# One transformer layer on one core: the first group's score products dealt out over four projection chunks, and the value products moved ahead of the second pair of heads in every step

## The chip, the cores and the metric

The kernel runs on one core of one Trainium2 chip. The metric is the device time of one execution in microseconds (us), as the median of several runs. A core has five engines that run their own instruction streams and wait for each other by semaphores: PE (TensorE, matrix products into PSUM), DVE (VectorE), ACT (ScalarE), POOL (GpSimd) and SP (SyncE, which issues most DMAs). PSUM has eight banks of 128 x 512 fp32; here a bank is the unit that a product fills and that DVE or ACT must have read before PE fills it again.

## The reference

```python
x = input                                   # (4, 1024, 256) fp32
xn = layernorm(x)
q, k, v = xn @ q_w, xn @ k_w, xn @ v_w      # 16 heads of 16 columns
s = q k^T / 4 - slope[h] * |i - j|, causal
x = x + (softmax(s) @ v) @ o_w
y = layernorm(x)
e = argmax(y @ centroids.T); alpha = sigmoid(y . centroids[e])
x = x + y + alpha * ffn_e(layernorm(y) * ln_g[e] + ln_b[e])    # 8 experts, 256 -> 1024 -> 256, relu
```

## The kernel before, in words

The program has three stretches. **Projections:** the 4096 tokens go through in eight chunks of 512 (`chunk(b, f)`, numbered k = 0 to 7 here). In a chunk DVE normalises the next chunk's rows, PE makes eight fp32 products for q and k (four PSUM banks 2 to 5, index i), turns the next chunk's rows with eight transposes, and makes eight products for v. ACT copies each q or k bank out as bf16 (`parts`, first part); DVE takes the residual of it from the bank, rounds that to a second bf16 part (a cast), POOL subtracts to get a third; SP stores the three parts to DRAM, and loads them back by groups in another layout (`load_group`: 13 DMAs).

**Attention:** 16 groups (n), each one batch and four heads. A group walks over 12 steps (s) of `STEPS`, blocks of 128 keys by up to 512 queries, narrower on the diagonal: 512, 384, 256, 128 columns for steps 0 to 3, 512 for steps 4 to 8, 384, 256, 128 for steps 9 to 11. In a step of group n PE makes, in a fixed order written out in `group`:

- `exp_scores(.., p)`, two score products for one pair of heads p into banks 2p and 2p+1. ACT takes the exponential of each pair, POOL zeroes what lies above the diagonal. Called E0 (pair 0) and E1 (pair 1) here.
- `score_chunk(n + 1, .., h)`, four score products (h = 0 to 3) of the **next** group, of which DVE takes row maxima only (`maximum`): called C0 to C3. They go to a ring of three banks, `RING = (7, 4, 5)`, in the order of `ring_jobs`; a product waits until the bank's earlier content has been read. Their widths by step (`CHUNKS`) are 512, 256, 384, 128, 384, 256, then 512 for steps 6 to 10, and 128 for step 11. Some other products (turning the maxima, the outputs, the later stages) take turns in the same ring between steps.
- `values(..)`, the value products of the step two earlier, four heads side by side in bank 6: called V. After steps 3 and 11 of a group (a half), ACT copies bank 6 out (`copy_o`, in ACT's order behind both exponentials of steps 5 and 1), and the next half's first V, in step 6 or step 2, waits for that copy (`o_sb_s`).

Groups 4 to 15 carry other work besides: odd ones the norm and routing of a chunk (`two`, `four`), even ones its output projection (`one`, `three`).

The maxima of group 0 have no group before them. They are made by 48 score products into banks 0 to 3, twelve of them inside chunk 7 and 36 after it, each product waiting until DVE has read the bank. Then group 0 starts.

**Experts:** the tokens, sorted by expert, go through 39 tiles. The change does not touch this.

The order in which each engine meets its work is the order in which the code is written. Nothing else schedules it.

Of the kernel before, what the change touches and what calls it, by code (L numbers as in the profile page):

```python
# [45 lines left out]
KS, KE = 99, 102  # L46

# [152 lines left out]
def layer_kernel(nc, x, wq, wk, wv, wo, cent, ln_g, ln_b, w1, b1, w2, b2,  # L200
# [9 lines left out]
    with ctx:  # L210
# [227 lines left out]
        def chunks_of(eng, body):  # L438

            body(0, 0, False)  # L440
            body(0, 1, False)
            with eng.Fori(1, B - 1) as b:
                body(b, 0, False)
                body(b, 1, False)
            body(B - 1, 0, False)
            body(B - 1, 1, True)
# [104 lines left out]
        def _(sp):  # L551
# [36 lines left out]
            def chunk(b, f):  # L588
# [4 lines left out]
                if (b, f) == (1, 0):  # L593
# [8 lines left out]

            for b in range(B):
                for f in range(2):
                    chunk(b, f)
            load_group(1, 1)
            for f in range(2):
                sp.wait_ge(parts_out[f], 64 * B)
# [48 lines left out]
            put_maxima(0, 0, 0)  # L657
# [28 lines left out]
        def _(pool):  # L686
# [21 lines left out]
            inv_std(0, 1, stats, var_s, rstd_s)  # L708

            def chunk(b, f, last):  # L710
                if not last:
                    inv_std(1 - f, 2 * b + f + 2, stats, var_s, rstd_s)
                for i in range(4):
                    k = 8 * b + 4 * f + i + 1
                    pool.wait_ge(part2_s, k)
# [3 lines left out]
            chunks_of(pool, chunk)  # L719


# [24 lines left out]

            pool.wait_ge(v_sb, 2 * CH)
            group_values(0, 0)
            maxima_parts(0, 0)
            maxima_parts(0, 1)  # L750
# [130 lines left out]
        def _(act):  # L881
# [7 lines left out]
            copy_xt(1, 0)  # L889
            def chunk(b, f, last):  # L890
                for i in range(4):
                    act.wait_ge(qk_ready, 8 * b + 4 * f + i + 1)
                    after(act, parts_out[f], 64 * b)

                    act.activation(parts[:, f, i, 0:HALF], ps[:, 2 + i, :], ACT.Copy,
                                   scale=HD ** -0.5 if i < 2 else 1.0).then_inc(part1_s, 1)
                if not last:
                    copy_xt(2 * b + f + 2, 1 - f)
                for w in range(2):
                    act.wait_ge(v_ready, 4 * b + 2 * f + w + 1)  # L900

                    dst = va[:, bass.ds(b * G * KT * 64, G * KT * 64)].rearrange("p (g k c) -> p k g c", g=G, k=KT)
                    k0 = 4 * f + 2 * w
                    for k in range(2):
                        last_copy = act.copy(dst[:, k0 + k],
                                             ps[:, 6 + w, k * D:(k + 1) * D].rearrange("p (g c) -> p g c", g=G))
                    last_copy.then_inc(v_sb, 1)

            chunks_of(act, chunk)
            act.wait_ge(tab_ready, 1)  # L910
            act.copy(tabT[:, :], ps[:, 6, 0:TABS]).then_inc(tab_sb, 1)


# [79 lines left out]
            copy_mt(0, 0)  # L993
# [75 lines left out]
        def _(dve):  # L1069
            def norm_stats(src, f, k, s_stats):  # L1070

                for t in range(TC):
                    last = dve.bn_stats(st6[:, f, t], src[:, f, t])
                last.then_inc(s_stats, 1)
                wait_apart(dve, s_stats, 2 * k - 1)
                for t in range(TC):
                    last = dve.bn_aggr(mv[:, f, t], st6[:, f, t])
                last.then_inc(s_stats, 1)

            def normalise(dst, src, f, k, s_rstd, s_out):  # L1080
                dve.wait_ge(s_rstd, k)
                for t in range(TC):
                    last = dve.tensor_scalar(dst(t), src[:, f, t], mv[:, f, t, 0:1], rstd[:, f, t:t + 1],  # L1083
                                             ALU.subtract, ALU.mult)
                last.then_inc(s_out, 1)


            def layer_norm(b, f, k):
                dve.wait_ge(x_got[f], 16 * b + 16)
                norm_stats(x_in, f, k, stats)  # L1090
                normalise(lambda t: xn[:, f, t], x_in, f, k, rstd_s, xn_s)

            layer_norm(0, 0, 1)
# [37 lines left out]
            def chunk(b, f, last):  # L1131
                if not last:
                    layer_norm(b + f, 1 - f, 2 * b + f + 2)
                for i in range(4):
                    k = 8 * b + 4 * f + i + 1
                    p1 = parts[:, f, i, 0:HALF]
                    if last:
                        for c in range(DC):
                            maximum(0, i // 2, (2 * i + c) % HG)
                    dve.wait_ge(part1_s, k)  # L1140
# [655 lines left out]
```

## Time and profile before

| | us |
|---|---|
| median of 3 runs | 983.94 (983.84 to 986.07) |
| the profiled execution, its own time | 983.94 |
| its span, first to last instruction | 981.8 |
| PE busy | 915.3 (93% of the span) |
| DVE busy | 646.4 (66%) |
| ACT busy | 516.4 (53%) |
| POOL busy | 446.1 (45%) |

The profiled execution took as long as the median run, and 2.1 us of it lie outside the span. PE's busy time counts a matrix product until its modelled end, so neighbouring products overlap, and a busy PE may still be waiting a little between two of them.

### The profile page before, as it was taken

To read this page: it belongs to the slowest core of one execution; us is meant where nothing else is said; L and a number is where in the kernel's file an instruction comes from. 1 tells how busy PE (TensorE), PEld (TensorE's weight loads), DVE (VectorE), ACT (ScalarE), POOL (GpSimd) and SP (SyncE) were. 2 spreads that over 40 slices of the span, in tenths; PEclk is the share of its full clock that TensorE was granted. 3 is DMA by queue.
4 is the path that set the end of the run, shared out by engine and by line. 5 is a ranking of instruction groups with operands and counts; after the bars stand their busy time and mean duration, and the time that the engine had idled before them with its cause. 6 is when DMAs were issued, how large, how long until landed. Compare 5 with 4: busy or idle time off the path is not lost.

```text
span 981.8 us, 19306 instructions
## 1 busy us (share of the span) xinstructions
PE 915.3 (93%) x6105; PEld 553.3 (56%) x6106; DVE 646.4 (66%) x2086; ACT 516.4 (53%) x869; POOL 446.1 (45%) x755
## 2 busy tenths in 40 slices
PE   5999899999999999999999999973999999999996
PEld 3665333333343444433444434353999999999995
DVE  5667988888888788888888887155334434444342
ACT  2444166676756666667567566824344344443440
POOL 4544223322248676666585776861122232232321
PEclk9999789999999999999999999985999999999998
DMA  7783654225650753456428505754812111111100
GB/s 231 178 257 139 130 67 57 44 35 67 89 65 21 114 67 57 76 68 89 79 32 132 67 19 134 286 144 109 295 47 64 39 44 57 47 56 34 44 25 0
DMA packets 68011, 88.53 MB, mean 90 GB/s; under 512 B 9899, under 2 KB 52254, under 8 KB 67746
## 3 DMA queue, kind: packets, MB, share of 16 engines
q1 hardware_dynamic: 62948, 75.04, 37.2%
q0 software_dynamic: 4992, 12.61, 4.3%
q8 instruction: 36, 0.59, 0.3%
q14 instruction: 35, 0.29, 0.1%
HBM read 63.88 MB, written 26.10 MB: 92 GB/s over the span
## 4 chain that ended last, share of the span: by engine, by line
PE 82%; DVE 12%; issue 2%; ACT 1%; DMA 1%; POOL 1%; POOLq 0%; DVEq 0%; ACTq 0%
PE ps L1711 14%; PE ps L1721 14%; PE ps L1478 13%; PE ps L1406 13%; PE ps L1459 10%; PE ps L1418 6%; DVE ps L1105 5%; PE ps L1351 5%; PE ps L1519 3%; PE ps L1435 3%; DVE mx L1108 3%; DVE st L1173 1%; DVE arena L1167 1%; DVE mx L1105 1%; ACT arena L986 1%
## 5 line engine op out<-in xcount | busy, mean ns | idle before, releaser
L986 ACT ACTIVATE arena<-ps 128x1024 f32<-128x1024 f32 (+3 forms) x384 | 295.9, 813 | 127.1 <-PE ps L1459 125.2
L1105 DVE CUSTOM_DVE_ANT_0 ps<-ps,maskF 128x512 f32<-128x512 f32 (+3 forms) x512 | 240.3, 514 | 40.4 <-PE ps L1406 36.6
L1406 PE MATMUL ps<-arena 99*128 99x512 bf16 (+3 forms) x768 | 233.6, 338 | 19.7 <-DVE mx L1105 11.3
L1406 PEld LDWEIGHTS ps<-arena 99*128 99x128 bf16 x768 | 73.5, 97 | 211.8 <-DVE mx L1105 87.7
L1459 PE MATMUL ps<-arena 102*128 102x512 bf16 (+3 forms) x768 | 190.3, 329 | 1.0 <-DVE mx L1105 0.7
L1108 DVE TENSOR_REDUCE mx<-ps 128x1 f32<-128x512 f32 x256 | 164.4, 685 | 27.9 <-PE ps L1406 26.0
L1478 PE MATMUL ps<-arena 128*32 128x512 f32 (+3 forms) x1536 | 163.7, 498 | 0.0
L795 POOL TENSOR_SCALAR_AFFINE_SELECT arena<-arena 128x512 f32<-128x512 f32 x128 | 81.3, 635 | 152.4 <-ACT arena L986 151.4
L1711 PEld LDWEIGHTS ps<-arena 128*128 128x128 f32 x1248 | 146.9, 194 | 3.5 <-issue 1.6
L1711 PE MATMUL ps<-arena 128*128 128x128 f32 x1248 | 147.2, 277 | 1.2 <-DVE arena L1313 1.2
L1721 PE MATMUL ps<-arena 128*128 x624 | 141.3, 380 | 0.0
L1042 ACT ACTIVATE arena<-ps,tabT 128x128 f32<-128x128 f32 x156 | 44.5, 368 | 161.5 <-PE ps L1711 161.5
L858 POOL DMA_INDIRECT arena<-packed_tokens,ids x39 | 40.2, 1031 | 195.2 <-DVE arena L1341 184.2
L1721 PEld LDWEIGHTS ps<-arena 128*128 128x128 f32 x624 | 115.5, 190 | 14.2 <-issue 0.2
L1321 DVE TENSOR_SCALAR arena<-ps,tabT 128x128 f32<-128x128 f32 x156 | 43.9, 344 | 106.7 <-PE ps L1711 106.7
L1459 PEld LDWEIGHTS ps<-arena 102*128 102x128 bf16 x768 | 69.0, 98 | 37.4 <-ACT arena L986 6.9
L1351 PE MATMUL ps<-identF,arena 128*128 128x128 f32 x398 | 62.9, 281 | 20.0 <-DVE arena L1083 9.7
L1050 ACT COPY arena<-arena 128x2048 f32 x39 | 74.0, 1899 | 10.9 <-SPq L673 9.0
L1105 DVE DVE_READ_ACCUMULATOR2_ANT mx<- 128x1 f32 x512 | 71.8, 140 | 0.0
L1351 PEld LDWEIGHTS ps<-identF,arena 128*128 128x128 f32 x398 | 48.9, 144 | 29.3 <-issue 20.4
L1478 PEld LDWEIGHTS ps<-arena 128*32 128x32 f32 x1536 | 30.3, 108 | 57.4 <-issue 40.6
L1418 PE MATMUL ps<-arena 128*128 128x512 f32 x128 | 58.8, 605 | 0.8 <-ACT arena L887 0.8
(154 smaller groups left out, 871.6 us busy)
## 6 DMA issues: line engine op xcount, KB each, us to landing
arena<-qk_parts SPq DMA_DIRECT2D x192, 128.0 KB
arena<-in_L_ffn_w_dram SPq DMA_DIRECT2D x16, 1024.0 KB, 10.9
qk_parts<-arena SPq DMA_DIRECT2D x32, 384.0 KB, 2.6
packed_tokens<-arena SPq DMA_DIRECT2D x8, 1026.0 KB, 7.9
arena<-in_L_attn_x_dram SPq DMA_DIRECT2D x16, 512.0 KB, 5.2
arena<-mrows SPq DMA_DIRECT2D x96, 4.0 KB, 1.8
b2r<-in_L_ffn_b_dram SPq DMA_DIRECT2D x1, 1024.0 KB
arena<-packed_tokens,ids POOLq DMA_INDIRECT x39, 3.4
```

The source lines that it names most:

```text
L795: pool.affine_select(out=block_cols, in_=block_cols, pattern=[[0, HG], [1, P]], compare_op=ALU.is_ge, fill=0.0, base=0, channel_multiplier ...
L986: act.activation(probs[s % 3][:, 2 * p:2 * p + 2, c:], ps[:, 2 * p:2 * p + 2, c:], ACT.Exp).then_inc(exp_s, 1)
L1050: act.copy(first[:, u], w_cols[:, bass.ds(e * EACH, DC * F)]).then_inc(first_s, 1)
L1105: dve.tensor_tensor_reduce(src, src, maskF[:, HALF - w:], 1.0, LOW, ALU.add, ALU.max, dst).then_inc(max_s, 1)
L1108: dve.tensor_reduce(dst, src, AX, ALU.max).then_inc(max_s, 1)
L1351: return pe.transpose(dst, src, identF[0:rows, 0:rows])
L1406: pe.matmul(ps[:, score_bank(n, s, h), 0:chunk_cols(s)], q_aug[u][0:KS, t // 4, h, (t % 4) * P:(t % 4 + 1) * P], k_aug[u][0:KS, h, c * HAL ...
L1418: mm = pe.matmul(ps[:, 2 + i, :], wqkv[:, i // 2, c, m:m + P], xnT[:, f, c], start=(c == 0), stop=(c == DC - 1))
L1459: mm = pe.matmul(ps[:, h, c:], k_aug[u][0:KE, h, kt * P:(kt + 1) * P], q_aug[u][0:KE, half, h, c:], start=True, stop=not (s in DIAG and st ...
L1478: mm = pe.matmul(ps[32 * h:32 * h + 32, 6, c:], v_grp[u][:, kt, h, :], probs[s % 3][:, h, c:], start=(kt == 0), stop=(s in (3, NS - 1)))
L1711: mm = pe.matmul(ps[:, 1 + b // 4, b % 4 * P:(b % 4 + 1) * P], first[:, u, c * F + b * P:c * F + (b + 1) * P], eT[:, u, c], start=(c == 0) ...
L1721: mm = pe.matmul(ps[:, 5 + u, 0:D], hT[:, b], w_cols[:, bass.ds(e * EACH + (DC * F + b * D), D)], start=(b == 0), stop=(b == FC - 1))
```

## The change

It has two parts. In the first, the projections are written out chunk by chunk (no loop), and the 48 score products and maxima of group 0 are dealt out twelve to a chunk over chunks 4 to 7. To make room, the cast to the second part moves from DVE to ACT, the transposes move behind the first half of v, and from chunk 4 on DVE's norm work is cut into rows between the maxima. SP loads group 1 and puts down group 0's first maxima during chunks 5 and 6. In the second part, V moves in every step from between C2 and C3 to a place ahead of E1.

```diff
+EARLY = 4
+EACH_CHUNK = 48 // (CH - EARLY)
...
@@ score_bank
     if n == 0:
-        return h % 2 if s < 3 else h
+        i = (4 * s + h) % EACH_CHUNK
+        return i % 2 + (2 if i >= 8 else 0)
...
@@ scalar: chunk
+                def second_part(i):
+                    act.wait_ge(resid_s, 4 * k + i + 1)
+                    act.copy(parts[:, f, i, HALF:2 * HALF], resid[:, i % 2]).then_inc(part2_s, 1)
...
+                first_part(1)
+                second_part(0)
+                first_part(2)
+                second_part(1)
...
@@ vector: chunk
-                    dve.wait_ge(resid_s, k)
-                    dve.tensor_copy(parts[:, f, i, HALF:2 * HALF], resid[:, i % 2]).then_inc(part2_s, 1)
...
+                for i in range(4):
+                    maxima(2 * i)
+                    maxima(2 * i + 1)
+                    residual_part(k, i)
+                    if k < CH - 1:
+                        normalise(k + 1, (i,))
+                for i in range(4):
+                    maxima(8 + i)
+                    if k < CH - 2:
+                        row_sums(k + 2, (i,))
...
@@ tensor: group
                     if not is_last:
                         score_chunk(n + 1, nxt, s, 0)
                         score_chunk(n + 1, nxt, s, 1)
+                    if s >= 2 or n > 0:
+                        values(*behind)
                     exp_scores(n, u, s, 1)
+                    if n == s == 0:
+                        pe.wait_ge(v_sb, 2 * CH)
                     if not is_last:
                         score_chunk(n + 1, nxt, s, 2)
-                    if s >= 2 or n > 0:
-                        values(*behind)
                     if not is_last:
                         score_chunk(n + 1, nxt, s, 3)
...
@@ tensor
-            for s in range(3, NS):
-                for h in range(HG):
-                    score_chunk(0, 0, s, h)
-                if s == 6:
-                    turn_maxima(0, 0)
...
+                def early_scores(at):
+                    if k < EARLY:
+                        return
...
+                    if at in (8, 9):
+                        pe.wait_ge(resid_s, 4 * k + at - 7)
+                    elif at >= 2:
+                        pe.wait_ge(max_s, first + at - 1)
+                    score_chunk(0, 0, (first + at) // HG, (first + at) % HG)
```

The first place is PE's order from the last half of v in chunk 7 to the start of group 0. L1435 is a v product, L1406 a score product of group 0 (C), L1351 the transpose of the expert tables, L1450 the transpose of the maxima, L1459 group 0's first E0. Before:

```order
L1435 MATMUL ps<-arena 128x256 x2
L1406 MATMUL ps<-arena 128x384 [waits max_s]
L1351 MATMUL ps<-identF,tabs 128x112 [waits tabs_in,v_sb,resid_s]
L1406 MATMUL ps<-arena 128x128 [waits max_s] x4
L1406 MATMUL ps<-arena 128x384 [waits max_s] x4
L1406 MATMUL ps<-arena 128x256 [waits max_s] x4
L1406 MATMUL ps<-arena 128x512 [waits max_s] x4
L1450 MATMUL ps<-identB,mparts 48x128 [waits mparts_s]
L1406 MATMUL ps<-arena 128x512 [waits max_s] x16
L1406 MATMUL ps<-arena 128x128 [waits max_s] x4
L1459 MATMUL ps<-arena 128x512 [waits m_in0,aug_in1,tab_sb,max_s]
```

The same place now; a v product is L1678, a score product of group 0 L1437, E0 L1458:

```order
L1678 MATMUL ps<-arena 128x256 [waits v_sb]
L1678 MATMUL ps<-arena 128x256
L1437 MATMUL ps<-arena 128x128 [waits max_s]
L1678 MATMUL ps<-arena 128x256 x2
L1437 MATMUL ps<-arena 128x128 [waits max_s]
L1458 MATMUL ps<-arena 128x512 [waits aug_in1,max_s,m_in0,resid_s]
```

The 36 products that stood alone between the last projection and E0 are gone from there; they now stand one by one between the products of chunks 4 to 7.

The second place is PE's order in steps 5 and 6 of group 1. L1459 is E, L1406 is C, L1478 is V. Before:

```order
L1459 MATMUL ps<-arena 128x512 [waits exp_s]
L1459 MATMUL ps<-arena 128x512
L1406 MATMUL ps<-arena 128x256 [waits max_s] x2
L1459 MATMUL ps<-arena 128x512 [waits exp_s]
L1459 MATMUL ps<-arena 128x512
L1406 MATMUL ps<-arena 128x256 [waits ot_sb]
L1478 MATMUL ps<-arena 32x128 [waits causal_s]
L1478 MATMUL ps<-arena 32x128 x3
L1406 MATMUL ps<-arena 128x256 [waits max_s]
```

```order
L1406 MATMUL ps<-arena 128x512 [waits max_s]
L1478 MATMUL ps<-arena 32x512 [waits exp_s,o_sb_s]
L1478 MATMUL ps<-arena 32x512 x3
L1406 MATMUL ps<-arena 128x512 [waits max_s]
```

And now (E is L1458, C is L1437, V is L1477), the two steps on end:

```order
L1437 MATMUL ps<-arena 128x256 [waits max_s] x2
L1477 MATMUL ps<-arena 32x128 [waits causal_s]
L1477 MATMUL ps<-arena 32x128 x3
L1458 MATMUL ps<-arena 128x512 [waits exp_s]
L1458 MATMUL ps<-arena 128x512
L1437 MATMUL ps<-arena 128x256 [waits ot_sb]
L1437 MATMUL ps<-arena 128x256 [waits max_s]
L1458 MATMUL ps<-arena 128x512 [waits exp_s]
L1458 MATMUL ps<-arena 128x512
L1437 MATMUL ps<-arena 128x512 [waits max_s] x2
L1477 MATMUL ps<-arena 32x512 [waits exp_s,o_sb_s]
L1477 MATMUL ps<-arena 32x512 x3
```

V has moved up past E1 and C2: C2 and C3 now stand side by side, and only E0 lies between them and the next step's C0 and C1.

## Rows read from the trace of the kernel before

**Rows 1.** The page: busy tenths, granted clock in 40 slices, the chain by engine.

```profile
PE   5999899999999999999999999973999999999996
...
PEclk9999789999999999999999999985999999999998
...
PE 82%; DVE 12%; issue 2%; ACT 1%; DMA 1%; POOL 1%; POOLq 0%; DVEq 0%; ACTq 0%
```

**Rows 2.** Stretches: busy us (instructions) of each engine, granted clock, DMA share, GB/s.

```profile
58.90:70.09 11.19, 11.19 (x41) 6.91 (x41) 9.31 (x23) 4.65 (x10) 5.43 (x6) 1.00 0.61 208
...
108.00:123.81 15.81, 13.24 (x29) 2.88 (x29) 15.78 (x47) 0.26 (x1) 0.44 (x3) 0.59 0.66 77
123.81:131.40 7.59, 7.59 (x26) 3.37 (x27) 5.20 (x19) 4.52 (x6) 2.37 (x7) 0.50 0.02 4
131.40:155.19 23.79, 23.12 (x167) 8.29 (x165) 20.61 (x63) 15.40 (x22) 6.04 (x13) 1.00 0.55 69
...
214.58:244.28 29.70, 28.60 (x204) 10.65 (x204) 26.07 (x83) 20.46 (x30) 9.02 (x21) 1.00 0.45 55
276.88:310.89 34.01, 32.46 (x237) 13.32 (x236) 28.50 (x90) 21.80 (x33) 21.29 (x36) 1.00 0.38 49
310.89:343.37 32.48, 31.36 (x225) 13.18 (x223) 27.04 (x91) 21.59 (x34) 21.76 (x45) 1.00 0.61 100
```

**Rows 3.** The timeline from 93 us, chunk 7: start, us, engine, line, what.

```profile
93.18 0.38 PE L1406 MATMUL ps<-arena 99*128 99x512 bf16 x1
...
94.26 0.38 PE L1406 MATMUL ps<-arena 99*128 99x512 bf16 x1
```

**Rows 4.** The timeline at 123 us: group 0's first E0.

```profile
123.81 0.61 PE L1459 MATMUL ps<-arena 102*128 102x512 bf16 x1 [0.72 <-DVE mx L1105]
```

**Rows 5.** Lines by shape, chunk 4 (58.9 to 70.1 us): busy us, mean ns.

```profile
L1146 DVE CAST arena<-arena 128x512 bf16<-128x512 f32 x4 | 3.1, 773 | 0.1
...
L895 ACT ACTIVATE arena<-ps 128x512 bf16<-128x512 f32 x4 | 2.4, 597 | 4.3 <-PE ps L1418 4.3
...
L1351 PE MATMUL ps<-identF,arena 128*128 128x128 f32 x8 | 1.0, 273 | 0.0
```

**Rows 6.** The timeline of group 2: steps 2 to 3, and step 11.

```profile
221.45 0.34 PE L1406 MATMUL ps<-arena 99*128 99x384 bf16 x1
...
221.85 0.28 PE L1459 MATMUL ps<-arena 102*128 102x128 bf16 x2
...
222.51 0.23 PE L1406 MATMUL ps<-arena 99*128 99x128 bf16 x1 [0.38 <-DVE mx L1105]
...
242.63 0.28 PE L1459 MATMUL ps<-arena 102*128 102x128 bf16 x2
...
243.27 0.23 PE L1406 MATMUL ps<-arena 99*128 99x128 bf16 x1 [0.36 <-DVE mx L1108]
```

**Rows 7.** The timeline of group 2, steps 5 to 7.

```profile
227.47 0.43 PE L1478 MATMUL ps<-arena 128*32 128x128 f32 x8
...
227.83 0.28 PE L1406 MATMUL ps<-arena 99*128 99x256 bf16 x1
...
228.63 0.59 ACT L924 COPY arena<-ps 128x512 f32<-128x512 f32 x1
...
228.81 0.60 PE L1459 MATMUL ps<-arena 102*128 102x512 bf16 x2
...
229.25 0.38 PE L1406 MATMUL ps<-arena 99*128 99x512 bf16 x1
...
229.56 1.06 PE L1478 MATMUL ps<-arena 128*32 128x512 f32 x8
...
230.56 0.39 PE L1406 MATMUL ps<-arena 99*128 99x512 bf16 x1
...
230.98 0.69 DVE L1108 TENSOR_REDUCE mx<-ps 128x1 f32<-128x512 f32 x1 [0.30 <-PE ps L1406]
...
231.73 0.10 PEld L1406 LDWEIGHTS ps<-arena 99*128 99x128 bf16 x1 [0.36 <-DVE mx L1108]
```

More of the change, by code:

```diff
@@ L436, in wait_apart, with chunks_of @@
                 eng.sem_inc(apart, 1)
[L438 to L446, printed above, removed]
+        def chunks_of(body):
+            for k in range(CH):
+                body(k, k // 2, k % 2)
         def groups_of(body):
@@ L601, in chunk @@
                                  parts[:, f, i].rearrange("p (a t) -> p a t", a=3)).then_inc(parts_out[f], 16)
[L603 to L608, printed above, removed]
+                    if k == CH - 2 and i == 1:
+                        put_maxima(0, 0, 0)
+                if k == CH - 3:
+                    load_group(1, 1)
             def put_maxima(n, u, half):
@@ L655, in group @@
                     load_weights(0)
-            put_maxima(0, 0, 0)
+            for b in range(B):
+                for f in range(2):
+                    chunk(b, f)
+            for f in range(2):
+                sp.wait_ge(parts_out[f], 64 * B)
             groups_of(group)
@@ L887, in copy_xt @@
                     act.copy(xnT[:, f, c], ps[:, c, :]).then_inc(xt_sb, 1)
[L889 to L911, printed above, removed]
             def copy_mt(n, half):
@@ L1129, in step_maxima @@
                     dve.tensor_tensor(mx[:, 3], mx[:, 1], mx[:, 2], ALU.max).then_inc(comb_s, 1)
-            def chunk(b, f, last):
-                if not last:
-                    layer_norm(b + f, 1 - f, 2 * b + f + 2)
-                for i in range(4):
[L1135 to L1140, printed above, removed]
-                    after(dve, part3_s, k - 2)
-                    dve.scalar_tensor_tensor(out=resid[:, i % 2], in0=ps[:, 2 + i, :],
-                                             scalar=HD ** -0.5 if i < 2 else 1.0, in1=p1,
-                                             op0=ALU.mult, op1=ALU.subtract).then_inc(resid_s, 1)
-                    dve.wait_ge(resid_s, k)
-                    dve.tensor_copy(parts[:, f, i, HALF:2 * HALF], resid[:, i % 2]).then_inc(part2_s, 1)
@@ L1148, in _, with residual_part @@
-            chunks_of(dve, chunk)
-            for s in range(2, NS):
-                step_maxima(0, s)
+            def residual_part(k, i):
+                f, at = k % 2, 4 * k + i
+                dve.wait_ge(part1_s, at + 1)
+                after(dve, part3_s, at - 1)
+                dve.scalar_tensor_tensor(out=resid[:, i % 2], in0=ps[:, 2 + i, :],
+                                         scalar=HD ** -0.5 if i < 2 else 1.0, in1=parts[:, f, i, 0:HALF],
+                                         op0=ALU.mult, op1=ALU.subtract).then_inc(resid_s, 1)
@@ L1153, in _ @@
+            row_sums(0)
+            normalise(0)
+            chunks_of(chunk)
+            dve.wait_ge(max_s, 48)
+            dve.tensor_tensor(mx[:, 3], mx[:, 1], mx[:, 2], ALU.max).then_inc(comb_s, 1)
             dve.wait_ge(fill, 1)
@@ L1664, in _ @@
+            chunks_of(chunk)
+            pe.wait_ge(resid_s, 4 * CH)
             groups_of(group)
```

191 lines of the change are left out of this document (123 added, 68 removed).

## The prediction

> **What bounds the kernel now.** I read the page first. PE is busy in nearly every slice, and the chain that ended last runs over PE for 82% of the span and over DVE for 12% [rows 1]. So I follow PE, and ask where it waits. The table of stretches shows three regimes [rows 2]. A projection chunk takes 11.19 us, and PE is busy for all of it: PE is the bound. From 108.0 to 123.8 us DVE is busy 15.78 of 15.81 us, PE has 29 products and its granted clock falls: there the 36 stand-alone score products of group 0 wait for DVE to read their banks. At the end of it PE idles 0.72 us for DVE's last maximum and starts group 0's first E0 at 123.81 [rows 4]. Then come the groups. A group without side work (1 to 3) takes 29.70 us, with DVE busy 26.07 of it and ACT 20.46; an odd later one takes 34.01 and an even one 32.48 [rows 2]. PE's busy time hides small waits here, so I went to the timeline of group 2. C2 of step 3 could have started behind E1's two 128-column products, at 221.85 + 0.11 = 221.96, and started at 222.51: 0.55 us of wait for DVE. C2 of step 11 could have started at 242.74 and started at 243.27: 0.53 [rows 6]. These waits belong to the ring of three banks: C2 takes the bank of the last step's C3. So the second part has a target of about 1.1 us a group, plus some 0.15 of smaller ones by my reading.
>
> **First part.** It removes the DVE-bound stretch. Chunk 4 starts at 58.90 [rows 2] and E0 at 123.81 [rows 4]: 64.9 us before. Now PE does there four chunks of 11.19, less the eight transposes that the last chunk lacks (1.0 us busy with its tail [rows 5], so 0.9; 43.9 in all), and the 48 score products. A chunk's remaining 10.3 us are eight products of 512 columns and eight of 256, so 0.86 for one of 512. In chunk 7, where they already alternate, one such product and one score product recur every 94.26 - 93.18 = 1.08 us [rows 3], so a 512-column score product costs 0.215 or little more, and a narrower one in proportion to its columns: 0.16, 0.11, 0.055. For four heads, six blocks of 512 and two each of 384, 256, 128 come to 4 x 1.94 = 7.8. Two small transposes with their switches add 0.5. PE's work is 52.2 us, so E0 can start at 111.1, plus about 0.9 for the last maximum behind the last product: 112.0, and the gain is 11.8.
>
> Is PE still the bound there? DVE: 48 maxima cost it less than a plain group's 26.07 [rows 2], so 6.5 a chunk; its own work in chunk 4 is 9.31 less the four casts that leave, 3.1 [rows 5], so 6.2. Together 12.7 against PE's 13: just below it, and in lockstep, since two banks alternate. A slip of 0.3 a chunk would cost 1.2 in all, and if DVE were the bound throughout about 3. ACT takes the casts; no row shows it doing one, and its nearest is the 0.597 us of the first part [rows 5]: 4 x 0.6 on top of 4.65 makes 7.0 of 13. What that delays is POOL's subtraction behind it and then DVE's residual two further on; 0 to 0.3 us a chunk, 0 to 2.4 over eight, of which I take 0.3 in all. SP's extra DMAs stand earlier (13 loads of group 1, three of the maxima), behind stores that nobody waits for until group loads; DMA share is 0.61 there [rows 2], cost 0. Gain so far 11.5, with 9 and 13 as ends.
>
> The granted clock was 0.59 in that stretch and 0.50 for the first 7.59 us of group 0 [rows 2], the lower level, 1.2 GHz, after PE had streamed little. With the stretch gone PE goes from full chunks into group 0. Group 0 took 7.59 + 23.79 = 31.4 us [rows 2]; at the full level it should take a plain 29.7 less the value products of two steps and a turn of outputs that it lacks (1.1 and 0.4): 28.2 to 29.2. I take 2.5 of gain, 0 if the clock falls anyway, 3.2 at most. First part: 14 us, ends 9 and 16.
>
> **Second part.** V is the same work. Both switches between V and its neighbours stay, now C1 to V and V to E1. What changes is which products lie between a ring product and the one that needs its bank. How long a bank is taken: a 512-column product at 230.56, its maximum, and the next product in the bank at 231.73: 1.17 us. A 384-column one: 221.45 to 222.51, 1.06 [rows 6, 7]. For 256 columns I continue that line to 0.9.
>
> The ring has three banks, so C1 of a step takes C2's bank of the step before. Before, between these two stood C2, V, C3, E0 and C0, over 2 us. Now only C2, C3, E0 and C0 stand between. In full steps that is five products, 1.08 us, against 1.17: a wait of 0.09 where none was. Where the next step's E0 and C0 are narrow it is more. Into step 2: 0.22 + 0.22 + 0.16 = 0.60 against 0.9, wait 0.3. Into step 3: 0.32 + 0.11 + 0.055 = 0.49 against 1.06, 0.57. Into step 8: 0.09. Into step 10: 0.43 + 0.22 + 0.215 = 0.87, 0.30. Into step 11: 0.43 + 0.11 + 0.055 = 0.60, 0.57. Into steps 5, 7 and 9 another product has a turn in the ring, and C1 takes C3's bank; since C3's maximum now queues behind C2's, it ends 0.42 later (0.63 of DVE less the 0.215 between the products). Into step 7: 0.215 + 0.27 + 0.43 + 0.215 = 1.13 against 1.59, 0.46. Into step 9: 0.215 + 0.43 + 0.32 + 0.215 = 1.18 against 1.59, 0.41. Into step 5: 0.16 + 0.43 + 0.43 + 0.11 = 1.13 against 1.06 + 0.32, 0.25. Sum 2.95 us a plain group.
>
> V itself meets a second wait. In step 6 V needs ACT's copy of bank 6, which stands behind the exponential of step 5's E1. Before, the copy ended at 228.63 + 0.59 = 229.22 and V started at 229.56, 0.3 to spare [rows 7]. Now E1 of step 5 comes later by V of step 5, 227.83 - 227.47 = 0.36 and a switch of 0.1 [rows 7]; and V comes earlier by E1 and C2 of step 6 (228.81 to 229.25 is E1 alone, then 0.215 [rows 7]), 0.65 together. 0.46 + 0.65 - 0.3 = 0.8 us of wait. In step 2, by the same reckoning with narrower products, 0.4. What queues behind V on PE is now E1, C2 and C3, so ACT's next exponential is late too. Together 1.2 a group.
>
> Gone: the 0.55 and 0.53 of C2 and the small ones, 1.2 in all. Net 2.95 + 1.2 - 1.2 = 2.95 us a plain group. Groups with side work have more products between steps (odd ones cover step 2 and the copy's waits, even ones step 8 and 10) but also more turns in the ring, which bring the 0.42. From both sides I take 2.0 and 3.5, and 3.0 as value, nearest the plain group. Fifteen groups have ring products: 45 us, ends 30 and 52. Group 15 has only the copy's waits, under 1 us, left in the ends.
>
> **The sum.** 983.9 - 14 + 45 = 1015 us. The profiled execution is the median run itself, 983.94, so nothing has to be carried over.
>
> **The rivals.** *The order is neutral or helps*: if DVE kept ahead so that the banks came free sooner than my 1.17, the new waits would vanish and 1.2 a group come back: 984 - 14 - 0 to 18, 952 to 970. For it: DVE has 3.6 us idle in a plain group [rows 2]. Against it: the 1.17 was read where DVE had idled 0.30 us before that maximum [rows 7], so there is no queue in it to shorten. It decides if the turnaround is under about 0.7 us. 0.12.
>
> *Only the copy's waits come*, the ring's being made up by a later wait of the same length: 984 - 14 + 16 x 1.2 = 989. 0.07. It would need waits that overlap; the ring's and the copy's stand one after the other on PE.
>
> *The clock falls in the groups.* PE would idle oftener, and in the stretch with waits of this kind the clock fell to 0.59 [rows 2]. Each 7.6 us at the lower level cost group 0 about 2.5 us, so a fifth of the group phase (100 us) there adds 33: about 1048. Against it: every stretch of groups from 131.40 on held 1.00, its waits included [rows 2]. 0.06. The Trainium skill (TensorE: Matmul & The Clock Gate, A second HAM failure mode: psum-queue depth-cycling) tells of a kernel whose clock swung between the levels because cycling through PSUM banks left PE idle briefly between products. By that rule the groups would lose time beyond the waits; so far the trace does not agree, since the ring's waits stood at a granted 1.00 [rows 2].
>
> *The first part fails*: DVE, in lockstep with PE in chunks 4 to 7, keeps the stretch at its old length. 984 + 45 = 1029. The 12.7 against 13 speaks against it, narrowly. 0.05.
>
> **How the numbers follow.** The forecast has 0.70: 1015, its own ends 998 (30 and 16) to 1027 (52 and 9). The range 988 to 1029 takes in the copy alone and the failing first part; outside it lie the helpful order and the clock, 0.18. About 0.3% is what a measurement of this kernel can tell from no change: faster 0.13 (the helpful order and a thin edge of the copy alone), same 0.03 (another edge of it), slower 0.84.
>
> **What the profile will show.** E0 of group 0 at 112 us and the clock at 1.00 there. Plain groups of 32.7 instead of 29.7. C1, not C2, waiting for DVE; V of steps 2 and 6 waiting for ACT's copy of bank 6. I am wrong if plain groups stay under 30.5, if V starts in step 6 without a wait, or if chunks 4 to 7 take over 14.5 us each.

## The result, and the profile after

The changed kernel takes 1021.01 us (median of 4 runs, 1018.52 to 1023.24) against 985.01 us for the kernel before in the same comparison (983.84 to 986.18): a ratio of 1.0365, 95% interval 1.0338 to 1.0392. It is 36 us slower, where the prediction had 31 (1015 from 984). Two of its four runs, at a mean granted clock of 0.975, took 1022.22 and 1023.24 us, the other two, at 0.98, 1018.52 and 1019.81; the profiled one is the first.

In the profiled execution the span is 1020.5 us, 38.7 over that of before. The page, with the rows that answer to [rows 1]: busy tenths and granted clock in 40 slices, and the chain by engine.

```profile
PE   5999999899998998998999999985699999999996
...
PEclk9999899999999999999999999996699999999998
...
PE 69%; DVE 18%; POOL 4%; issue 3%; ACT 2%; DMA 2%; POOLq 0%; DVEq 0%; ACTq 0%
```

DVE holds 18% of the chain in place of 12%: what grew most is time in which PE waits for DVE. POOL holds 4% in place of 1%; a wait of PE for it comes below, with the second part alone. The stretches show where. They answer to [rows 2] (chunk 4, the last chunk, group 0, a plain group, an odd one and an even one; busy us of PE, PEld, DVE, ACT, POOL, then granted clock, DMA share, GB/s):

```profile
59.60:74.07 14.47, 13.68 (x53) 7.29 (x52) 12.84 (x41) 6.79 (x14) 5.91 (x6) 1.00 0.70 242
102.59:115.21 12.62, 12.62 (x46) 6.98 (x46) 9.32 (x19) 5.84 (x13) 4.58 (x4) 1.00 0.45 155
115.21:149.53 34.32, 31.26 (x192) 11.44 (x191) 25.64 (x81) 20.20 (x29) 8.25 (x20) 0.90 0.42 64
149.53:181.98 32.45, 29.57 (x205) 10.75 (x203) 25.96 (x83) 20.48 (x30) 8.99 (x21) 1.00 0.41 51
...
282.57:319.50 36.93, 33.42 (x236) 13.55 (x235) 28.01 (x88) 21.51 (x33) 20.89 (x36) 1.00 0.35 45
319.50:355.54 36.04, 32.65 (x225) 13.35 (x223) 27.47 (x93) 22.20 (x35) 21.95 (x45) 1.00 0.58 90
```

E0 of group 0 starts at 115.21 in place of 123.81 (-8.6). Group 0 is 34.32 long in place of 31.38 (+2.9). A plain group takes 32.45 in place of 29.70, with the same DVE and ACT busy time; groups 1 to 14 together, from start to start, 41.1 more. Group 15 takes 2.2 more and the rest 1.1 more. That is the 38.7.

Group 0 first. The timeline at its start answers to [rows 4] (start, us, engine, line, what, and in brackets the idle time before it and what ended it):

```profile
115.21 0.38 PE L1458 MATMUL ps<-arena 102*128 102x512 bf16 x1
...
117.39 0.70 DVE L1121 CUSTOM_DVE_ANT_0 ps<-ps,maskF 128x512 f32<-128x512 f32 x1 [1.32 <-DMA qk_parts<-arena]
...
118.20 0.39 PE L1437 MATMUL ps<-arena 99*128 99x512 bf16 x1 [1.25 <-DVE mx L1121]
```

VectorE stops at a wait that stands ahead of its group loop: all stores of `parts` must have landed. Before, nearly 16 us of stand-alone score products lay between the last projection and this wait. Now the last store of chunk 7 is still under way, and C3 of step 0 waits behind it.

Then a plain group. The timeline of group 2, steps 2 and 3, and V of step 6, answers to [rows 6] and [rows 7]:

```profile
187.21 0.75 PE L1437 MATMUL ps<-arena 99*128 99x384 bf16 x2
...
187.67 0.58 ACT L902 COPY arena<-ps 128x512 f32<-128x512 f32 x1
...
188.35 1.07 PE L1477 MATMUL ps<-arena 128*32 128x512 f32 x8 [0.39 <-issue]
...
190.02 0.22 PE L1437 MATMUL ps<-arena 99*128 99x128 bf16 x1
...
190.63 0.23 PE L1437 MATMUL ps<-arena 99*128 99x128 bf16 x1 [0.39 <-DVE mx L1121]
...
197.37 0.58 ACT L902 COPY arena<-ps 128x512 f32<-128x512 f32 x1
...
198.00 1.07 PE L1477 MATMUL ps<-arena 128*32 128x512 f32 x8 [0.50 <-ACT arena L902]
```

C0 and C1 of step 2 take 0.75 us together where two such products back to back take 0.49: 0.26 of wait. C1 of step 3 could follow C0's 128 columns at 190.08 and starts at 190.63: 0.55. V of step 2 starts 0.10 behind the end of ScalarE's copy (187.67 + 0.58 = 188.25), and V of step 6 0.05 behind it (197.95). Read so, product by product (start less the end of the product ahead, means of groups 1 to 3), the waits that moved are, in us:

| | step: before, after (predicted for after) |
|---|---|
| C1 | 2: 0, 0.26 (0.30); 3: 0, 0.55 (0.57); 5: 0, 0.23 (0.25); 7: 0.03, 0.38 (0.46); 8: 0, 0.15 (0.09); 9: 0, 0.35 (0.41); 10: 0, 0.30 (0.30); 11: 0.08, 0.56 (0.57) |
| V | 2: 0.10, 0.57 (0.4 more); 6: 0.10, 0.67 (0.8 more) |
| C2 | 3: 0.54, 0; 10: 0.08, 0; 11: 0.52, 0 |

(0.10 of it stands ahead of every V, in every step.) C1 has 2.67 more, V 1.03 more and C2 1.13 less; 2.57 of the 2.75 us by which a plain group grew. Most of the rest is the product that turns the maxima, between steps 0 and 1: it now waits 0.2 longer.

Chunks 4 to 7 are the last place. The timeline of chunk 4:

```profile
60.54 1.41 DVE L1092 BATCH_NORM_STATS2 st<-arena 128x6 f32<-128x256 f32 x4 [3.66 <-DMA arena<-in_L_attn_x_dram]
...
71.11 1.06 PE L1384 MATMUL ps<-identF,arena 128*128 128x128 f32 x8 [0.50 <-DVE arena L1106]
```

VectorE starts the chunk 3.66 us late, behind the load of chunk 5's x; and the transposes wait for the last normalised rows, here 0.50 us. How late the load lands differs between executions of the same code: the stop is 3.66 to 4.80 us in the profiles with this order of loads, and chunk 4 14.47 to 15.55 us long where its code is unchanged.

### The profile page after: what moved, and what is told of

It reads as the page before. It is cut to its first block, busy times and chain, and to the rows that moved or that the text cites. A ratio compares the mean times of both kernels' runs of the same rounds, so it can differ in the third digit from the quotient of the medians.

```text
span 1020.5 us, 19180 instructions
## 1 busy us (share of the span) xinstructions
PE 926.5 (91%) x6105; PEld 555.3 (54%) x6106; DVE 633.7 (62%) x2054; ACT 535.8 (53%) x901; POOL 446.0 (44%) x755
## 4 chain that ended last, share of the span: by engine, by line
PE 69%; DVE 18%; POOL 4%; issue 3%; ACT 2%; DMA 2%; POOLq 0%; DVEq 0%; ACTq 0%
PE ps L1760 14%; PE ps L1477 13%; PE ps L1770 13%; PE ps L1458 9%; PE ps L1437 9%; DVE ps L1121 7%; DVE mx L1124 6%; PE ps L1691 3%; PE ps L1508 3%; PE ps L1384 2%; DMA arena<-in_L_attn_x_dram 1%; PE ps L1678 1%; POOL arena L499 1%; DVE mx L1121 1%; DVE arena L1106 1%
## 5 line engine op out<-in xcount | busy, mean ns | idle before, releaser
L964 ACT ACTIVATE arena<-ps 128x1024 f32<-128x1024 f32 (+3 forms) x384 | 308.2, 812 | 203.8 <-PE ps L1458 202.4
L1437 PE MATMUL ps<-arena 99*128 99x512 bf16 (+3 forms) x768 | 216.4, 330 | 33.0 <-DVE mx L1121 13.4
L1458 PE MATMUL ps<-arena 102*128 102x512 bf16 (+3 forms) x768 | 191.9, 331 | 0.1
L1477 PE MATMUL ps<-arena 128*32 128x512 f32 (+3 forms) x1536 | 164.5, 500 | 7.2 <-ACT arena L902 3.6
L1437 PEld LDWEIGHTS ps<-arena 99*128 99x128 bf16 x768 | 73.7, 98 | 142.5 <-DVE mx L1121 60.3
L1458 PEld LDWEIGHTS ps<-arena 102*128 102x128 bf16 x768 | 55.6, 98 | 135.7 <-ACT arena L964 69.0
L1691 PE MATMUL ps<-arena 128*128 128x512 f32 x128 | 63.1, 615 | 0.8 <-ACT arena L890 0.8
L712 POOL TENSOR_TENSOR arena<-arena 128x512 bf16<-128x512 f32 x32 | 36.8, 1157 | 45.2 <-ACT arena L980 45.2
```

What stands on the lines that cost most here:

```text
L964: act.activation(probs[s % 3][:, 2 * p:2 * p + 2, c:], ps[:, 2 * p:2 * p + 2, c:], ACT.Exp).then_inc(exp_s, 1)
L1437: pe.matmul(ps[:, score_bank(n, s, h), 0:chunk_cols(s)], q_aug[u][0:KS, t // 4, h, (t % 4) * P:(t % 4 + 1) * P], k_aug[u][0:KS, h, c * HAL ...
L1458: mm = pe.matmul(ps[:, h, c:], k_aug[u][0:KE, h, kt * P:(kt + 1) * P], q_aug[u][0:KE, half, h, c:], start=True, stop=not (s in DIAG and st ...
L1477: mm = pe.matmul(ps[32 * h:32 * h + 32, 6, c:], v_grp[u][:, kt, h, :], probs[s % 3][:, h, c:], start=(kt == 0), stop=(s in (3, NS - 1)))
L1691: mm = pe.matmul(ps[:, 2 + i, :], wqkv[:, i // 2, c, m:m + P], xnT[:, f, c], start=(c == 0), stop=(c == DC - 1))
```

## The experiments

My theory was that each wait is real and local: the ring of three banks at C1, ScalarE's copy at V, and in the first part the stores and VectorE's order. The main rivals were that the order of V costs TensorE time by itself, and that the groups are slow only because the first part brings the engines into them in another phase.

**The first part alone.** V goes back between C2 and C3.

```diff
-                    if s >= 2 or n > 0:
-                        values(*behind)
                     exp_scores(n, u, s, 1)
...
                         score_chunk(n + 1, nxt, s, 2)
+                    if s >= 2 or n > 0:
+                        values(*behind)
```

> First part alone: the changed kernel with a step's value products back between C2 and C3. My theory (the first part gains what group 0's start shows, the second part costs the rest): E0 of group 0 at 115.2 us as in the changed kernel, plain groups back at 29.7 us, so 8.6 us less at the start, about 1.3 us back in group 0 where VectorE waits for chunk 7's stores, and a time 6 to 9 us below the kernel before (976 to 979). If the step of my prediction holds (14 us, with group 0 at full clock): 971. Rival, that the first part loses in group 0 what it gains ahead of it: 983 to 987.

Measured: 975.56 us against 985.42, ratio 0.9908 (0.9894 to 0.9922), 9.9 us faster and just below the 976 to 979 expected. Its stretches (chunk 4, group 0, a plain group):

```profile
60.02:75.57 15.55, 13.69 (x53) 7.29 (x52) 12.83 (x41) 6.79 (x14) 5.90 (x6) 1.00 0.70 243
116.71:147.14 30.43, 27.76 (x193) 10.50 (x192) 25.95 (x83) 20.25 (x30) 8.91 (x21) 1.00 0.51 73
147.14:176.84 29.70, 28.60 (x203) 10.66 (x204) 26.08 (x83) 20.46 (x30) 9.02 (x21) 1.00 0.46 56
```

A plain group is that of before to a hundredth. The first part is a gain, of two thirds of the 14 us predicted, and the groups' phase does not depend on it.

**The second part alone.** In the kernel before, V moves ahead of E1.

```diff
+                    if s >= 2 or n > 0:
+                        values(*behind)
                     exp_scores(n, u, s, 1)
                     if not is_last:
                         score_chunk(n + 1, nxt, s, 2)
-                    if s >= 2 or n > 0:
-                        values(*behind)
```

> Second part alone: the kernel before with a step's value products moved ahead of the second pair of E. My theory (the order of the group costs by itself, at C1 behind two score banks' maxima and at V behind ScalarE's copy of bank 6): plain groups at 32.4 us, 2.7 to 2.9 us more in groups 0 to 15, so 43 to 47 us over the kernel before (1028 to 1032). Rival, that the groups are slow because the first part leaves VectorE and ScalarE in another phase at E0 of group 0: under 1010.

Measured: 1029.21 us, ratio 1.0442 (1.0428 to 1.0456), 43.8 slower. Its stretches (a plain group, an even one):

```profile
191.20:223.65 32.45, 29.57 (x205) 10.75 (x203) 25.96 (x83) 20.48 (x30) 8.98 (x21) 1.00 0.39 51
328.72:364.75 36.03, 32.63 (x225) 13.33 (x223) 27.47 (x93) 22.20 (x35) 21.94 (x45) 1.00 0.55 90
```

They are the changed kernel's lengths. The order alone costs what the groups lost, and the phase is ruled out.

One wait in it had not been foreseen. At the end of step 0 PE turns the maxima of a half, and needs their bf16 parts (`mparts`) from GpSimd. PE's waits for these over all groups (us in all, times, longest), in the kernel before and with the second part alone:

```profile
PE ps L1450 <- POOL mparts L741: 1.2, 6, 0.2
```

```profile
PE ps L1450 <- POOL mparts L741: 6.5, 9, 1.1
```

That is 5.3 us more, some 0.9 in each even group from 6 on and 0.6 in group 15. With the first part alone it is 1.2 again. In GpSimd's queue the parts stand behind the mask of the group before's step 11, which waits for the exponential of E1, and E1 now stands behind V; in the even groups two pieces of packing, 1.2 us each, stand there too. That this is the whole cause was not tried by a run of its own.

**ScalarE's copy earlier.** In the changed kernel, the copy of bank 6 stands between the two exponentials of steps 1 and 5.

```diff
                                ACT.Exp).then_inc(exp_s, 1)
-                    if s == 1 and n > 0:
-                        copy_o(n - 1, 1)
-                    if s == 5:
-                        copy_o(n, 0)
+                        if p == 0 and s == 1 and n > 0:
+                            copy_o(n - 1, 1)
+                        if p == 0 and s == 5:
+                            copy_o(n, 0)
```

> The changed kernel, with ScalarE's copy of bank 6 (o_sb) between the two exponentials of steps 1 and 5 in place of behind both. My theory: V of steps 2 and 6 waits for that copy (0.46 and 0.56 us more than V elsewhere), so these waits go, the waits of C1 (2.6 us of a plain group over before) stay, and a plain group is 31.4 to 31.7 us in place of 32.45: 11 to 16 us below the changed kernel (1005 to 1010). Rival, that V of these steps waits for the exponentials or for the order of the engine itself: 1019 to 1023. Rival, that the second exponential, now later by the copy (0.58 us), makes E1 or E0 of the next step wait as long: 1017 to 1023, with the wait named at E.

Measured: 1011.41 us, ratio 1.0272 (1.0258 to 1.0286), 9.6 below the changed kernel. Its stretches (a plain group, an odd one), and its timeline in steps 2 and 3 of group 2:

```profile
147.01:178.43 31.42, 29.44 (x205) 10.72 (x203) 25.96 (x83) 20.38 (x30) 8.98 (x21) 1.00 0.37 53
347.75:385.01 37.26, 34.25 (x253) 14.43 (x252) 28.58 (x89) 21.54 (x33) 24.77 (x43) 1.00 0.37 45
```

```profile
183.01 0.59 ACT L902 COPY arena<-ps 128x512 f32<-128x512 f32 x1 [0.34 <-PE ps L1477]
...
183.65 0.75 PE L1437 MATMUL ps<-arena 99*128 99x384 bf16 x2
...
184.34 1.06 PE L1477 MATMUL ps<-arena 128*32 128x512 f32 x8
...
186.61 0.23 PE L1437 MATMUL ps<-arena 99*128 99x128 bf16 x1 [0.39 <-DVE mx L1121]
```

V of step 2 follows C1 at once, while C1's waits stay (0.75 for two products; 0.39 idle). A plain group loses 1.03 us, as expected. The expectation for the whole was too large: an odd group from 7 on keeps its 37.26, since the projection and the transposes of its side work lie between the steps and had covered the copy already, and even ones lose 0.5. The waits for the copy are shown. By the lengths of the groups they are worth about 9 us of the 44; the 9.6 holds also the clock of group 0, which is 1.00 in this profile and 0.90 in that of the changed kernel.

**Short maxima.** Both orders, with each row maximum over the last 128 columns of a score chunk alone, so that VectorE gives a bank back sooner.

```diff
-                src = ps[:, score_bank(n, s, h), 0:w]
+                src = ps[:, score_bank(n, s, h), w - P:w]
```

> The kernel before, with each row maximum taken over the last 128 columns of its score chunk alone in place of up to 512: a score bank comes free sooner, and nothing else changes. (The maximum only shifts the exponentials; it is no longer that of the whole row.) My theory: the waits of C1 and C2 for VectorE (1.95 us of a plain group) go: plain groups 27.8 to 28.1 us, and with less for VectorE to do ahead of group 0, 945 to 957 in all. Rival, that these waits are TensorE's own change of operation: groups stay at 29.7.

> The changed kernel with the same short maxima. My theory: all waits of C1 go (3.4 us of a plain group), those of V for ScalarE's copy in steps 2 and 6 stay, so plain groups are 29.0 to 29.3 us, about 1.1 us over those of the kernel before with short maxima where the full maxima have 2.75; even groups some 0.5 over, odd groups equal; in all within 6 us of the kernel before with short maxima, where the change as made costs 36. Rival, that the order costs TensorE time by itself: groups 2.5 us or more over those of the kernel before with short maxima, and 25 to 35 us more in all.

Measured: 966.16 us for the order of before (ratio 0.9809, 0.9794 to 0.9824) and 980.76 for the changed one (0.9952, 0.9936 to 0.9967). A plain group in the one and in the other, in two fences:

```profile
180.96:209.27 28.31, 28.15 (x204) 10.84 (x204) 14.83 (x83) 20.30 (x30) 9.03 (x22) 1.00 0.42 59
```

```profile
174.04:203.78 29.74, 28.43 (x205) 10.81 (x203) 14.01 (x83) 20.46 (x30) 9.01 (x22) 1.00 0.42 55
```

The difference of the orders falls from 2.75 to 1.43 us with DVE's busy time nearly halved, and 1.1 of the rest is again V behind the copy; its timeline in the changed order:

```profile
188.36 0.58 ACT L902 COPY arena<-ps 128x512 f32<-128x512 f32 x1
...
188.99 1.06 PE L1477 MATMUL ps<-arena 128*32 128x512 f32 x8 [0.50 <-ACT arena L902]
```

So the ring's waits do hang on the maxima, and the rival (2.5 or more left) falls. My totals missed: both kernels are slower than I wrote, since waits of 0.2 to 0.3 us stay in steps 3 and 11, and the two stand 14.6 us apart, not within 6. The first part's gain is in that: groups 1 to 14 together differ by 19.6 us, where they differ by 41.1 with full maxima. Odd and even groups differ by 0.65 and 2.2 us there. In the even ones V now waits in steps 2 and 6 (0.70 and 0.46 us), where with full maxima one of the two waits was covered by the ring's. The largest wait left in the groups of the changed order is that for GpSimd's parts, which neither expectation had (1.9 us in the order of before):

```profile
PE ps L1447 <- POOL mparts L734: 12.4, 13, 1.8
```

So with the ring's waits gone PE meets GpSimd's queue.

**V as cover.** The first part, VectorE's wait for the stores moved to its first use (below), and V ahead of C2 in steps 3 and 11 alone; then also V between C0 and C1 in step 1. The first of the two, against the first part alone:

```diff
                     exp_scores(n, u, s, 1)
...
+                    if s in (3, NS - 1):
+                        values(*behind)
                     if not is_last:
                         score_chunk(n + 1, nxt, s, 2)
-                    if s >= 2 or n > 0:
+                    if s not in (3, NS - 1) and (s >= 2 or n > 0):
                         values(*behind)
```

> First part with the late wait for the stores, and the value products ahead of C2 in steps 3 and 11 alone, where C2 of the kernel before waits 0.54 and 0.52 us for VectorE's maxima; all other steps have V between C2 and C3. My theory (V is cover: it belongs ahead of the chunk whose bank is late): C2 of these steps no longer waits, C1 of steps 4 and 0 has time enough, plain groups 28.6 to 28.8 us, odd ones 0.5 and even ones 1.0 less: 12 to 15 us below the late wait alone (960 to 963). Rival, that the wait moves on to the next C1 or C3 as it does in the change: 971 to 977.

> The same, and V of step 1 between C0 and C1, where C1 waits 0.54 us in either order since the transposed maxima hold one of three ring banks. My theory: that wait goes too (V of step 1 is 0.42 us, so all but about 0.1 us of it): plain groups 28.1 to 28.3 us, 5 to 7 us below the variant with steps 3 and 11 alone (953 to 957). Rival, that C0 of step 2, with less ahead of it, or V of step 1, earlier, waits instead: no difference.

Measured: 964.77 us (ratio 0.9789, 0.9776 to 0.9803) and 963.13 (0.9782, 0.9769 to 0.9795). The first one's stretches (a plain group, an even one, an odd one) and its timeline in steps 1 to 3 of a plain group and in steps 3 and 4 of an odd one:

```profile
172.07:200.68 28.61, 28.24 (x205) 10.53 (x204) 26.06 (x83) 20.46 (x30) 9.05 (x22) 1.00 0.43 58
361.52:393.38 31.86, 31.55 (x233) 13.60 (x231) 27.25 (x93) 21.63 (x34) 21.50 (x44) 1.00 0.61 102
393.38:428.32 34.94, 33.21 (x252) 14.18 (x251) 28.67 (x89) 21.91 (x33) 25.27 (x44) 1.00 0.38 47
```

```profile
175.79 0.28 PE L1438 MATMUL ps<-arena 99*128 99x256 bf16 x1 [0.37 <-DVE mx L1121]
...
177.14 0.49 PE L1438 MATMUL ps<-arena 99*128 99x384 bf16 x2
...
179.55 0.85 PE L1478 MATMUL ps<-arena 128*32 128x384 f32 x8
...
180.34 0.28 PE L1438 MATMUL ps<-arena 99*128 99x128 bf16 x2
...
403.29 1.40 DVE L1207 BATCH_NORM_STATS2 st<-arena 128x6 f32<-128x256 f32 x4
...
405.00 0.82 PE L1438 MATMUL ps<-arena 99*128 99x384 bf16 x2 [0.71 <-DVE mx L1121]
```

A plain group falls by 1.09 and an even one by 0.9: C2 and C3 of step 3 follow V without a wait (180.34). An odd one does not gain (34.94 beside 34.89): VectorE's row sums of the side work stand behind the first maximum of step 3, and the wait that left C2 returns at C0 of step 4. So the whole, 964.77, missed the 960 to 963 expected. With V in step 1 too, a plain group gains 0.12 more, not 0.4. The timeline of the second variant in steps 1 and 2:

```profile
175.47 0.28 PE L1438 MATMUL ps<-arena 99*128 99x256 bf16 x1
...
176.36 0.75 PE L1438 MATMUL ps<-arena 99*128 99x384 bf16 x2
```

C1 of step 1 no longer stands idle, but C0 and C1 of step 2 take 0.75 in place of 0.49: the wait is met at the next C, as if VectorE's queue were late by a fixed amount in steps 0 to 2 (a reading, not tried further). That expectation failed and its rival held.

**The wait for the stores, moved.** First on the first part alone, then on the changed kernel.

```diff
-            for f in range(2):
-                dve.wait_ge(parts_out[f], 64 * B)
...
             def sum_reciprocals(n, half):
+                if n == half == 0:
+                    for f in range(2):
+                        dve.wait_ge(parts_out[f], 64 * B)
```

> First part alone, and VectorE's wait for chunk 7's stores of qk_parts moved from ahead of group 0's loop to its first use, ahead of the reciprocals of group 0 (step 9). My theory: the wait of VectorE (1.32 us in the changed kernel) and that of C3 in step 0 behind it (1.25 us) go, and the time is 1.0 to 1.5 us below the first part alone. Rival, that this stop of TensorE is what takes the clock to its lower level some 4 us into group 0: group 0 then runs at full clock, and the time is 3 to 5 us below the first part alone. Rival, that TensorE waits elsewhere for the same stores: no difference.

> The changed kernel, with VectorE's wait for chunk 7's stores moved to its first use, ahead of the reciprocals of group 0. My theory: C3 of step 0 no longer waits 1.25 us, group 0 is 31.8 to 32.3 us long (34.32 in the changed kernel, of which 1.2 are this wait and the rest 6.8 us at the lower clock), and the time is 1 to 2 us below that of the changed kernel. Rival, that the wait moves on to the reciprocals and the C behind them: no difference. Open is whether the clock falls again some 4 us into group 0: if it does with this stop gone, the stop is not its cause.

Measured: 975.07 us (ratio 0.9891, 0.9876 to 0.9907) beside 975.56, and 1018.97 (1.0347, 1.0333 to 1.0362) beside 1021.01. The times alone don't resolve a us. The length of group 0 does; in the first and the second:

```profile
116.04:145.30 29.26, 27.75 (x192) 10.48 (x191) 25.94 (x83) 20.26 (x30) 8.92 (x21) 1.00 0.53 75
```

```profile
115.58:146.50 30.92, 28.50 (x192) 10.67 (x191) 25.45 (x81) 20.01 (x29) 8.28 (x20) 1.00 0.49 71
```

Beside 30.43 in the first part alone, 1.17 us go, as the wait had said. Beside the 34.32 of the changed kernel 3.4 go, of which, by difference, 2.2 belong to the clock: the granted 0.90 of that profile (the stretch from 115.21 above) is 1.00 here. It is also 1.00 in the first part alone, which has the same stop of 1.3 us, so the stop by itself does not bring the clock down. What did in that execution stays open.

**Chunks 4 to 6.** On the last variant of V: the next chunk's rows normalised two after each of the first two residuals; chunk 5's x loaded ahead of group 0's loads; and both.

```diff
-                    if k < CH - 1:
-                        normalise(k + 1, (i,))
+                    if k < CH - 1 and i < 2:
+                        normalise(k + 1, (2 * i, 2 * i + 1))
...
-                if b < B - 1:
-                    sp.wait_ge(xn_s, 2 * b + f + 1)
+                k = 2 * b + f
+                if b < B - 1 and k != 3:
+                    sp.wait_ge(xn_s, k + 1)
                     load_x(b + 1, f)
...
                 if k == 2:
+                    sp.wait_ge(xn_s, 4)
+                    load_x(2, 1)
```

> The variant with V moved in steps 1, 3 and 11, and VectorE's normalising of the next chunk's rows in chunks 4 to 6 done two rows after each of the first two residuals, in place of one after each of four. My theory: the transposes of chunks 4 to 6 wait 0.3 to 0.6 us each for the last of these rows, 1.4 us in three; that goes, E0 of group 0 comes 1 to 1.5 us sooner, 961.5 to 962.5 in all. Rival, that VectorE, then later for the maxima, makes C wait instead: chunks 4 to 6 as long as before (15.2, 13.8 and 14.7 us) or longer.

> The variant with V moved in steps 1, 3 and 11, and the load of chunk 5's x issued ahead of group 0's loads in place of behind them and the stores of chunk 2. My theory: VectorE's stop of 3.66 us for that x ends, and chunk 4, 14.5 to 15.6 us in the profiles so far, takes 13.7 to 14.0 as chunk 5 does: 0.8 to 1.5 us sooner at E0, 961.5 to 962.5 in all. Rival, that group 0's loads, now later, hold C of chunk 4: chunk 4 at 15.5 us or more.

> Both of these together. My theory: they add: chunks 4 to 7 in 52.6 to 53.4 us where my prediction had 53.1, in all 960 to 962. Rival: no more than the better of the two.

Measured: 962.90, 962.16 and 960.85 us (the last 0.9752, 0.9738 to 0.9765) beside 963.13. Chunks 4, 5 and 6 took 15.24, 13.78 and 14.73 us in the variant that they start from, 14.74, 13.37 and 14.34 with the rows earlier, and 14.02, 13.78 and 14.74 with the load earlier. With both:

```profile
59.62:73.27 13.65, 13.37 (x54) 7.52 (x52) 10.96 (x33) 6.85 (x14) 5.25 (x5) 1.00 0.57 195
73.27:86.64 13.37, 12.96 (x54) 7.34 (x54) 11.39 (x41) 6.79 (x14) 5.86 (x6) 1.00 0.46 155
86.64:100.98 14.34, 14.30 (x56) 7.89 (x54) 12.18 (x30) 6.89 (x16) 7.06 (x11) 1.00 1.08 182
```

They add: chunk 4 to E0 is 1.3 us shorter with the rows earlier, 1.2 with the load earlier and 2.4 with both, of which the times can tell the sum alone. Of the first, 0.8 is from chunks 5 and 6, whose lengths repeat to a few hundredths; its 0.5 in chunk 4 lies within what that chunk moves between executions. This is the fastest kernel of the study, 24 us below the one before. With chunk 7's 12.6 (the same code as in the changed kernel) chunk 4 to E0 comes to 54.0, so my 52.6 to 53.4 was still about 0.6 short.

## Why the prediction was right on the whole, and where it was off

**Second part: 45 us predicted, 43.8 measured alone** (45.5 by the lengths of its groups). The mechanism was the one described. All eight joints at which C1 was to wait do, each within 0.08 us of its sum, which rested on two turnarounds of a bank read from [rows 6, 7], a third continued from them (0.9 us; the line through the two gives 0.95), and the products between. V waits for the copy in the two steps named; 1.03 us for 1.2, as the copy's wait in step 6 was sized at 0.8 and is 0.57. The plain group came to 2.75 for 2.95.

In the other groups the number is better than the reasons. They were all given 3.0; odd ones lost 2.4 (2.9 in group 5) and even ones 3.1 to 3.6, and that these errors cancel is luck. The prediction had no term for GpSimd's parts of the maxima: 0.9 us in an even group from 6 on, 5.3 in all. Group 15 lost 2.2, for the "under 1 us" given: with the copy earlier it is still 1.5 over before, of which the wait for these parts is 0.6.

**First part: 14 us predicted, 9.9 measured alone.** Stage by stage its profile gives 9.3, inside the interval of the times: chunk 4 to E0 takes 56.7 us in place of 65.1, 8.4 where 11.5 were taken, and group 0 0.95 less, where 2.5 were taken. (Chunk 4 of the kernel before starts with its first product at 58.73; the prediction had 58.90.) Three terms were off.
- PE in chunks 4 to 7: 3.1 us. The sum had 53.1 us from chunk 4 to E0 and 0.3 more for a slip; it takes 56.7 in the first part alone, 55.6 in the changed kernel and 54.0 with both repairs. I had compared DVE's total of 12.7 us a chunk with PE's 13 (it is 12.84 in chunk 4) and left out where in the chunk its work stands: the transposes wait for its last normalised rows (1.4 us in three chunks), and in chunk 4 it starts late behind a load, by 4.73 us in the first part alone, where a C then waits 1.4 us for its maximum.
- The wait for the stores: 1.2 us, not in the sum. The prediction said of SP's queue that nobody waits for its stores until group loads. VectorE does, and its wait had been hidden behind the very stretch that the change removes. A cover was taken away, and I had not asked what it covered.
- The clock in group 0: 2.5 us were taken, and 2.1 came (29.26 against 31.38, with the store's wait gone). In the changed kernel's own profile they did not.

**The sum** of the parts measured alone, -9.9 and +43.8, is 33.9; both together measured 36.0, inside the intervals. The two runs of the changed kernel at a mean granted clock of 0.98 are 34.2 over before.

**The rivals.** That the order is neutral falls with the second part alone. That only the copy's waits come falls with the copy moved: some 9 of 44 us go. A first part that fails is excluded by its own 0.9908. The clock's rival did not come: PE has some eleven waits of 0.15 to 0.57 us in a plain group and a granted 1.00 (the stretch from 149.53 above). The Trainium skill (TensorE: Matmul & The Clock Gate, A second HAM failure mode: psum-queue depth-cycling) tells of a kernel whose clock swung between its levels when cycling through PSUM banks left PE idle for moments between groups of products; in these groups the trace does not agree. The 6.8 us at the lower level in group 0 of the changed kernel's profile are the exception, and their cause is open.

**What the profile was to show.** Plain groups of 32.7 (32.45), C1 waiting in place of C2, V of steps 2 and 6 behind the copy: shown. E0 at 112 was missed by 3.2 us, the clock at 1.00 there held in the other ten profiles that come to group 0 in this way and not in that of the changed kernel, and chunk 6, at 14.73, passed the 14.5 that I had named as a sign of error; chunk 4 passes it in most other profiles (15.55 in the first part alone).

## What to carry to other kernels

In a ring of buffers, filler work belongs ahead of the product whose buffer comes free last; place it joint by joint, from the time between a product and the one that takes its bank, since a wait that is covered at one joint can return at the next, as it did here in the odd groups and behind step 1. Ask too what a product moved back holds up on other engines: with E1 behind V, GpSimd's parts of the maxima came late for the group behind. When a slow stretch is taken out, list the waits that ended inside it unseen, on every engine's queue, and price them. And compare an engine's order within a stage as well as its total: 12.7 us of work in 13 still came too late for the product that needed its last piece.

## What the runs showed of the hardware that was not expected

VectorE's normalising of 128x256 took 0.41 us an instruction before, and a mean of 0.68 in chunks 4 to 6 of the changed kernel, where nine of twelve begin beside a subtraction of GpSimd; before, none did. The timeline of chunk 6:

```profile
93.33 1.15 POOL L712 TENSOR_TENSOR arena<-arena 128x512 bf16<-128x512 f32 x1 [1.16 <-ACT arena L980]
...
93.58 1.06 DVE L1106 TENSOR_SCALAR arena<-arena,mv,rstd 128x256 f32<-128x256 f32 x1
...
95.89 1.15 POOL L712 TENSOR_TENSOR arena<-arena 128x512 bf16<-128x512 f32 x1 [1.41 <-ACT arena L980]
...
96.42 0.78 DVE L1106 TENSOR_SCALAR arena<-arena,mv,rstd 128x256 f32<-128x256 f32 x1
```

Both end 0.16 us behind the end of a subtraction that had begun first (94.48 and 94.64, 97.04 and 97.20). So do all nine, by 0.14 to 0.17 us; the other three take 0.40 to 0.41. This adds about 1.1 us a chunk to VectorE's work ahead of the transposes. The Trainium skill (SBUF — State Buffer, Who interferes with whom) states that VectorE in a two-port mode and GpSimd take a shared pair of ports by turns, and that the later one is blocked for the whole instruction. These rows agree, though they don't show in which mode the instruction ran.

Chunk 0, the same products in every kernel here, took between 12.66 and 14.23 us in the profiles. The granted clock rose to its full level at 15.2 us in the shortest (the variant with V moved in steps 1, 3 and 11) and at 18.4 in the longest (the first part with the late wait). So E0 of two executions differs by more than a us before the change does anything, and a term of that size is read from the length of a stage, not from when it starts; and not from that of chunk 4 in one execution either, which moves by as much with the landing of its load.
